# Flamingo block (RWKV attention and mixture of experts): other PSUM banks, another order of the slots, and low parts on another engine

## The edit

Gate gets two PSUM banks and up three, each released on its own (gate by silu, up by the product), where one pair of buffers of two banks was released by the product. The two banks for heads become one (`ps_h`). The lead of gate/up over down goes from 5 to 6 steps, the ring of hidden tiles from 6 to 7. The heads of a group's two pairs take slots 0 to 23 of a group with offsets of their own, in place of 7 slots apart. The keys of pair 2 and the statistics of pair 3 move ahead of the loop; the first group's routing moves into it. GpSimd makes 6 weight low parts in place of 3, and the first four wait (`sums_ready`) until VectorE begins a pair's reciprocals; the values of pair 1 move from GpSimd to VectorE. In a slot, VectorE does the product first. The low part of the products stays on VectorE.

```diff
...
-POOL_LOW = 3
+POOL_LOW = 6
...
-LEAD = 5
-HRING = 6
+LEAD = 6
+HRING = 7
...
-        ps_gu = ps("ps_gu", [P, 2, 2, GTOK])
+        ps_gate = ps("ps_gate", [P, 2, GTOK])
+        ps_up = ps("ps_up", [P, 3, GTOK])
         ps_acc = ps("ps_acc", [P, KH, GTOK])
-        ps_a = ps("ps_a", [P, GTOK])
-        ps_b = ps("ps_b", [P, GTOK])
-        ps_lg = ps_a[:, 0:BG * NE].rearrange("p (b e) -> p b e", e=NE)
+        ps_h = ps("ps_h", [P, GTOK])
+        ps_lg = ps_h[:, 0:BG * NE].rearrange("p (b e) -> p b e", e=NE)
         def keys_at(p):
-            return ps_acc[:, 0, :] if p == 1 else ps_a[:]
+            return {0: ps_up[:, 0, :], 1: ps_acc[:, 0, :], 2: ps_acc[:, 1, :]}.get(p, ps_h[:])
         def tail_at(p):
-            return ps_acc[:, 1, :] if p == 1 else ps_b[:]
+            return ps_up[:, 1, :] if p == 0 else ps_h[:]
...
-        def base(p):
-            return NJ * (p // 2) - 29 + 7 * (p % 2)
-
-        def stats_slot(p):
-            return base(p) - 3 if p % 2 == 0 else base(p - 1) + 2
-
-        def pair_at(m, off):
+        def base(g):
+            return NJ * g - 24 - LEAD
+
+        def pair_at(m, first, second):
             for p in range(PAIR, NP):
-                if base(p) + off == m:
+                if base(p // 2) + (second if p % 2 else first) == m:
                     return p
             return None
-        def stats_at(m):
-            for p in range(PAIR + 1, NP):
-                if stats_slot(p) == m:
-                    return p
-            return None
-
         def routed_at(m, off):
-            g = (m - off) // NJ
-            return g if (m - off) % NJ == 0 and 1 <= g < NG else None
+            at = m - off + LEAD
+            return at // NJ if at % NJ == 0 and 0 <= at // NJ < NG else None
...
+                    act_route_exp(act, g)
+                if (p := pair_at(m, 1, 8)) is not None and p > 2:
+                    act_exp(act, p)
+                if (g := routed_at(m, 3)) is not None:
+                    act_comb(act, g)
+                if m + LEAD < NU:
+                    act_silu(act, m + LEAD)
                 if 0 <= m + 1 < NU:
                     act_high(act, m + 1)
-                if 4 <= m + 9 < NJ:
-                    weight_high(act, m + 9)
-                if m == -3:
-                    act_comb(act, 0)
-                if (g := routed_at(m, -5)) is not None:
-                    act_route_exp(act, g)
-                if (g := routed_at(m, -3)) is not None:
-                    act_comb(act, g)
-                if (p := stats_at(m - 2)) is not None:
+                if (p := pair_at(m, -1, 0)) is not None and p > 3:
                     act_norm1(act, p)
-                if (p := pair_at(m, 3)) is not None:
-                    act_exp(act, p)
-                if (p := pair_at(m, 12)) is not None:
+                if (p := pair_at(m, 12, 21)) is not None:
                     act_norm2(act, p)
-                if (p := pair_at(m, 14)) is not None:
+                if (p := pair_at(m, 13, 22)) is not None:
                     act_x_high(act, p)
-                if m + LEAD < NU:
-                    act_silu(act, m + LEAD)
+                if POOL_LOW <= m + 10 < NJ:
+                    weight_high(act, m + 10)
...
-            pool_values(pool, 1)
-            for j in range(POOL_LOW):
-                pool_weight_low(pool, j)
+
+            pool.wait_ge(sums_ready, 1)
+            pool_weight_low(pool, 0)
+            pool_weight_low(pool, 1)
             pool_rsqrt(pool, ve2, rs2, 0, var2_ready, rs2_ready)
+            pool.wait_ge(sums_ready, 2)
+            pool_weight_low(pool, 2)
+            pool_weight_low(pool, 3)
             pool_rsqrt(pool, ve1, rs1, 2, var1_ready, rs1_ready)
             pool_rsqrt(pool, ve2, rs2, 1, var2_ready, rs2_ready)
+            pool_rsqrt(pool, ve1, rs1, 3, var1_ready, rs1_ready)
+            pool_weight_low(pool, 4)
+            pool_weight_low(pool, 5)
...
+            if begun is not None:
+                nc.vector.sem_inc(begun, 1)
...
+            dve.wait_ge(up_done, n + 1)
             h = hidden[:, n % HRING, :]
-            nc.vector.tensor_tensor(h, h, ps_gu[:, n % 2, 1, :], ALU.mult).then_inc(prod_ready, 1)
+            nc.vector.tensor_tensor(h, h, ps_up[:, n % 3, :], ALU.mult).then_inc(prod_ready, 1)
...
+            dve_sums(dve, ch, 0, 0)
+            dve_sums(dve, ch, 0, 1)
+            dve_inverse(dve, ch, 0, sums_ready)
+            dve_inverse(dve, ch, 1)
+            dve_mix(dve, ch, 0)
+            dve_mix(dve, ch, 1)
+            dve_residual(dve, 0)
+            dve.wait_ge(x2_ready, 1)
             for kh in range(KH):
-                dve_sums(dve, ch, 0, kh)
-            for kh in range(KH):
-                dve_inverse(dve, ch, kh)
-            for kh in range(KH):
-                dve_mix(dve, ch, kh)
-            dve_residual(dve, 0)
-            dve.wait_ge(kv_ready, KH)
-            dve.wait_ge(x2_ready, 1)
-            dve_scan(dve, ch, 1, 0)
-            dve_scan(dve, ch, 1, 1)
+                dve_values(dve, ch, 1, kh)
+                dve_scan(dve, ch, 1, kh)
...
-            dve_inverse(dve, ch, 0)
+            dve_inverse(dve, ch, 0, sums_ready)
...
-            dve_weight_low(dve, 3)
+            dve_stats1(dve, ch, 3)
+            dve_shift1(dve, 3)
             dve_x_low(dve, 1)
-            dve_route_logits(dve, ch, 0)
-            dve_route_weights(dve, ch, 0)
             for m in range(-LEAD, NU):
-                if m >= 0 and m % NJ == 0 and m > 0:
+                if m > 0 and m % NJ == 0:
                     dve_evacuate(dve, m // NJ - 1)
+                if (g := routed_at(m, 0)) is not None:
+                    dve_route_logits(dve, ch, g)
+                if m + LEAD < NU:
+                    dve_prod(dve, m + LEAD)
                 if 0 <= m + 1 < NU:
                     dve_low(dve, m + 1)
-                if 0 <= m + 2 < NU:
-                    dve_h(dve, m + 2)
-                if m == -4:
-                    dve_route_spread(dve, ch, 0)
-                if POOL_LOW < m + 8 < NJ:
-                    dve_weight_low(dve, m + 8)
-                if (g := routed_at(m, -6)) is not None:
-                    dve_route_logits(dve, ch, g)
-                if (g := routed_at(m, -5)) is not None:
+                if (g := routed_at(m, 0)) is not None:
                     dve_route_weights(dve, ch, g)
-                if (g := routed_at(m, -4)) is not None:
+                if (g := routed_at(m, 1)) is not None:
                     dve_route_spread(dve, ch, g)
-                if (p := stats_at(m)) is not None:
+                if POOL_LOW <= m + 9 < NJ:
+                    dve_weight_low(dve, m + 9)
+                if (p := pair_at(m, -3, -2)) is not None and p > 3:
                     dve_stats1(dve, ch, p)
-                if (p := stats_at(m - 1)) is not None:
+                if (p := pair_at(m, -2, -1)) is not None and p > 3:
                     dve_shift1(dve, p)
-                if (p := pair_at(m, 4)) is not None:
+                if (p := pair_at(m, 11, 20)) is not None:
+                    dve_shift2(dve, p)
+                if (p := pair_at(m, 2, 9)) is not None:
                     dve_values(dve, ch, p, 0)
+                    dve_values(dve, ch, p, 1)
+                if (p := pair_at(m, 3, 11)) is not None:
                     dve_scan(dve, ch, p, 0)
-                    dve_values(dve, ch, p, 1)
-                if (p := pair_at(m, 5)) is not None:
+                if (p := pair_at(m, 4, 12)) is not None:
                     dve_scan(dve, ch, p, 1)
+                if (p := pair_at(m, 5, 13)) is not None:
                     dve_sums(dve, ch, p, 0)
-                if (p := pair_at(m, 6)) is not None:
                     dve_sums(dve, ch, p, 1)
+                if (p := pair_at(m, 6, 15)) is not None:
                     dve_inverse(dve, ch, 0)
-                if (p := pair_at(m, 7)) is not None:
+                if (p := pair_at(m, 7, 16)) is not None:
                     dve_inverse(dve, ch, 1)
-                if (p := pair_at(m, 8)) is not None:
+                if (p := pair_at(m, 8, 17)) is not None:
                     dve_mix(dve, ch, 0)
                     dve_mix(dve, ch, 1)
                     dve_residual(dve, p)
-                if (p := pair_at(m, 10)) is not None:
+                if (p := pair_at(m, 10, 19)) is not None:
                     dve_stats2(dve, ch, p)
-                if (p := pair_at(m, 11)) is not None:
-                    dve_shift2(dve, p)
-                if (p := pair_at(m, 15)) is not None:
+                if (p := pair_at(m, 14, 23)) is not None:
                     dve_x_low(dve, p)
-                if m + LEAD < NU:
-                    dve_prod(dve, m + LEAD)
+                if 0 <= m + 3 < NU:
+                    dve_h(dve, m + 3)
...
+            if p >= 3:
                 pe.wait_ge(below_ready, p // 2)
```

(131 more changed lines are left out.)

## The computation

```python
x = x + tanh(g_xattn) * wkv(layernorm(x), ctx)    # 16 batches of 128 tokens, 256 channels; per channel along time:
#   y_t = (A + exp(u + k_t) v_t) / (B + exp(u + k_t));  A, B decay by exp(-exp(time_decay)), add exp(k_t) v_t, exp(k_t)
h = layernorm(x)
c = routing(softmax(h @ gate.T))                  # top 8 of 32 experts, those under 0.05 dropped, renormalised
for e in range(32):                               # 96 hidden channels each
    acc += (silu(h @ Wg[e].T) * (h @ Wu[e].T)) @ Wd[e].T * c[:, e]
out = x + tanh(g_ffn) * acc
```

## Where the time went without the edit

| what | before |
|---|---|
| measured time, median of 3 (lowest to highest) | 456.47 us (454.71 to 457.18) |
| the profiled execution's own time; its span | 454.5 us; 452.7 us |
| busy: TensorE / VectorE / ScalarE / GpSimd | 398.5 / 326.1 / 184.0 / 21.9 us |
| first gate matmul starts | 41.80 us |
| TensorE and VectorE busy in 75 to 80 us | 2.13 and 4.93 of 5.00 us |
| the same in 112 to 120 us | 3.45 and 7.05 of 8.00 us |
| the same in 200 to 250 us | 50.00 and 35.99 of 50.00 us |
| GpSimd's three weight low parts | 12.64 to 19.29 us |

### Profiler output for the unedited kernel

One profiled execution on the slowest core, in us unless ns is written; L12 is line 12 of the kernel. 1 busy time (PEld: TensorE's weight loads), 2 busy tenths in 40 slices (PEclk: granted clock), 3 DMA queues, 4 the chain that ended last, 5 costly groups with the idle time before them and its releaser, 6 DMA issues.

```text
span 452.7 us, 5221 instructions
## 1 busy us (share of the span) xinstructions
PE 398.5 (88%) x1936; PEld 186.5 (41%) x1936; DVE 326.1 (72%) x614; ACT 184.0 (41%) x309; POOL 21.9 (5%) x32
## 2 busy tenths in 40 slices
PE   1015977898799999999999999999999999999995
PEld 1013532343344444444444444444444444444441
DVE  5996799789786769789646879699646665555444
ACT  5414663464254562362244563533335222222221
POOL 3701000000000000000000000000000000000000
PEclk9999999899899999999999999999999999999999
DMA  7801452232410001000000000000000010000001
GB/s 255 270 0 35 134 181 69 72 100 73 159 51 1 0 2 46 1 1 0 1 0 1 1 18 31 0 1 0 1 1 1 0 48 1 0 1 0 1 0 46
DMA packets 11448, 18.19 MB, mean 40 GB/s; under 512 B 1184, under 2 KB 7328, under 8 KB 11424
## 3 DMA queue, kind: packets, MB, share of 16 engines
q1 hardware_dynamic: 11136, 17.83, 11.9%
q10 hardware_dynamic: 288, 0.04, 0.0%
HBM read 15.77 MB, written 2.10 MB: 39 GB/s over the span
## 4 chain that ended last, share of the span: by engine, by line
PE 65%; DVE 27%; ACT 5%; issue 2%; DMA 1%; DVEq 0%; ACTq 0%
PE ps_gu L692 42%; PE ps_acc L704 19%; DVE G L452 5%; DVE G L442 3%; DVE h_lo L373 3%; DVE hidden L517 3%; DVE hidden L510 3%; DVE G L447 2%; DVE w_lo L504 2%; DVE G L456 1%; DVE F L435 1%; DVE xT L461 1%; PE ps_b L650 1%; ACT L264 1%; ACT L295 1%
## 5 line engine op out<-in xcount | busy, mean ns | idle before, releaser
L692 PE MATMUL ps_gu<-xn_hi,w_hi 128*128 128x512 f16 x384 | 147.3, 383 | 4.0 <-DVE hidden L510 3.9
L692 PE MATMUL ps_gu<-xn_lo,w_hi 128*128 128x512 f16 x384 | 147.1, 383 | 0.0
L692 PE MATMUL ps_gu<-xn_hi,w_lo 128*128 128x512 f16 x384 | 147.1, 383 | 0.0
L295 ACT ACTIVATE hidden<-ps_gu 128x512 f32<-128x512 f32 x96 | 57.3, 597 | 211.0 <-PE ps_gu L692 210.8
L510 DVE TENSOR_TENSOR hidden<-hidden,ps_gu 128x512 f32<-128x512 f32 x96 | 65.9, 686 | 106.0 <-ACT hidden L295 105.2
L704 PE MATMUL ps_acc<-h_hi,w_hi 128*128 128x512 f16 x192 | 72.8, 379 | 1.1 <-DVE h_lo L373 1.0
L704 PE MATMUL ps_acc<-h_lo,w_hi 128*128 128x512 f16 x192 | 72.8, 379 | 0.0
L704 PE MATMUL ps_acc<-h_hi,w_lo 128*128 128x512 f16 x192 | 72.8, 379 | 0.0
L373 DVE TENSOR_TENSOR h_lo<-hidden,h_hi 128x512 f16<-128x512 f32 x96 | 65.7, 685 | 2.1 <-ACT h_hi L302 2.1
L302 ACT CAST h_hi<-hidden 128x512 f16<-128x512 f32 x96 | 58.7, 611 | 19.2 <-DVE hidden L517 17.6
L517 DVE TENSOR_TENSOR hidden<-hidden,comb 128x512 f32<-128x512 f32 x96 | 65.8, 685 | 0.0
(11 more groups left out here) (93 smaller groups left out, 225.9 us busy)
## 6 DMA issues: line engine op xcount, KB each, us to landing
w_stage<-in_weights SPq DMA_DIRECT2D x24, 384.0 KB, 3.0
x_nat<-in_x SPq DMA_DIRECT2D x8, 256.0 KB, 4.5
ctxT<-in_ctx SPq DMA_DIRECT2D x8, 256.0 KB, 5.5
xT<-in_xt SPq DMA_DIRECT2D x8, 256.0 KB, 5.9
out_y<-xT SPq DMA_DIRECT2D x8, 256.0 KB, 2.1
gate_w<-in_gate ACTq DMA_DIRECT2D x1, 32.0 KB, 2.9
par<-in_params ACTq DMA_DIRECT2D x1, 4.0 KB, 2.4
```

The lines of the kernel that those rows point to most:

```text
L295: nc.scalar.activation(hidden[:, n % HRING, :], ps_gu[:, n % 2, 0, :], ACT.Silu, scale=GU_UNSCALE).then_inc(silu_ready, 1)
L692: last = nc.tensor.matmul(ps_gu[:, n % 2, gu, :], w[:, j, col], xx[:, kh, tok], start=(kh == 0 and i == 0), stop=(kh == KH - 1 and i == 2))
```

## Expected

The prediction took the work after the start as bound by TensorE, with its own work unchanged. From 456.5 us it took 11 us of loop waits and 2 us at the start, giving 443.5 us, range 438 to 450.

## On the chip

Change in run time: -3.2%.

After the change the kernel takes 441.19 us (440.85 to 441.68, 4 runs), against 455.65 us for the kernel before on the same chip: ratio 0.968, 95% interval 0.9647 to 0.9714, 14.5 us less.

What follows compares the result with a forecast made beforehand.

Steps and rivals of the forecast that it cites:

- the placing of the heads: Heads in VectorE's slots: spreading them evens VectorE's load, against late residuals, most of the 15.4 us of TensorE waits.
- The loop term: From 45 us on: of TensorE's 15.4 us of waits, 11 us come back and about 4 stay.
- The reason given for what stays: While only gate/up runs (2.6 us slots), VectorE owes routing, products and the second pair's work at once; about 4 us stay.
- The step that failed: In the loop: up's third bank and the earlier product loosen TensorE's second wait, 3.9 us; no separate gain given.
- Low parts to GpSimd: Three weight low parts leave VectorE, as part of its relief in the loop; no separate gain given.
- The start: Before the first gate matmul: gating GpSimd gives 2.5 us, moved values cost 2 x 0.42 us; about 2 us earlier.
- The added statistics of pair 3: At the start: the added statistics of the fourth pair fit into a wait for ScalarE; no cost counted.
- The rival: One head bank makes TensorE wait for VectorE nine more times, 2.6 us each: 23 us added, 466.5 us; chance of slower 0.07.

## Review

### Why the prediction was right, and which terms were mis-sized

The forecast was 443.5 us in a range of 438 to 450; the measured 441.2 us lies in it, and the kernel became faster, as forecast.

**Main cause: the placing of the heads, as forecast.** In the kernel before, VectorE had a pair's scan, sums and reciprocals in five consecutive slots of the first group, on top of everything else, and wrote residuals late: TensorE stood 10.5 us ahead of the transposes of residuals. The kernel before with the heads' new slots and nothing else of the change took 440.0 us in place of 455.6, and its stretch from the first gate to the last down matmul shrank by 16.2 us (406.6 to 390.4). With the heads as dense as before and merely a slot more between residual and transposes, it took 451.5 us, and 13.7 of the 15.4 us of waits stayed, 8.7 of them for products: most of the gain is the spacing, not the slack. Not all of it is VectorE's load: with that slot more, 2.9 us of the waits ended, by the trace's times, with the low part of the first pair's norm, which is made from the bank that the second pair's transposes write: the pairs follow only seven slots apart. How the gain divides between the load and this bank, and between the two pairs, was not tried.

**The loop term, 11 of the 15.4 us of waits, came out nearly right by luck: two errors cancelled.** The waits gave back 8.3 us (15.4 to 7.1). Another 2.8 us came from the clock, which the forecast had left out: matmuls started 0.43 us apart in place of 0.216 for a while, which cost 4.0 us before and 1.2 us after; 2.7 us of the difference lay behind the two longest waits before (4.0 and 4.7 us). The whole stretch shrank by 12.2 us; 1.1 us of that is in neither sum.

**The reason given for what stays was wrong.** The forecast let 4 us stay, for a VectorE overloaded while only gate/up matmuls run. From 45 us to the first down matmul TensorE waited 0.3 us. 7.1 us stay in all, and 4.7 of them lie at the group boundaries (three waits for the last norm's low part, 2.4 us, two for the evacuation, 2.3 us), where VectorE is not full: from 140 to 400 us it is busy for 184.8 of 260 us.

**The step that failed: that the earlier product and up's third bank loosen the wait for the product.** That wait, 3.9 us before, is gone after, but neither of the two took it away: with the heads' slots alone it was 2.4 us, and with everything in the change but the separate banks and the new order it was 0.2 us. And the order cost time: the kernel after with only the order in a slot put back (product last on VectorE, silu last on ScalarE) took 434.5 us, 6.7 less, and its waits in the loop were 1.2 us in all. Put first, the product makes VectorE wait for the up matmuls of the same slot, with the slot's other work behind it: 0.78 us of such a wait stood ahead of the last norm's low part, for which TensorE then waited 0.83 us; such a wait stands at three group boundaries, and the evacuation is late in the same way. The third bank and the separate release were worth nothing in the old order: without them the kernel took 434.3 us. With the product first they were not tried. The part of the order that costs (VectorE's, or ScalarE's) was not tried apart either; the trace shows it on VectorE's queue.

**Low parts to GpSimd: no gain in the time.** The forecast named them as relief for VectorE. With parts 3 to 5 back on VectorE the kernel took 440.9 us, the same: the loop took 0.5 us more, and the start was shorter.

**The start, 2 us forecast, measured 1.3 us.** The sums did fall from 3.99 to 1.54 us, and ScalarE had the high part of pair 1's second norm ready 2.3 us earlier. But VectorE took up its low part only 1.7 us earlier: a shift of pair 3 ahead of it took 1.58 us in place of 0.15, as GpSimd's ungated fifth low part began just before it (0.6 us lost), and the logits of pair 0, moved behind pair 1's norm, took 0.3 us more ahead of the first gate matmul. The added statistics of pair 3 were to fit into a wait for ScalarE; beside that low part they did not. With parts 3 to 5 back on VectorE the shift took 0.16 us, and VectorE then still waited 0.77 us for ScalarE. The cause of the slow sums is shown: with GpSimd not held back they took 3.99 us again, and the kernel 445.0 us.

**The rival, TensorE waiting for the one head bank, did not come about.** It was priced at 23 us. In the two runs with the order in a slot put back the same single bank serves keys, tails, logits and routing weights, and TensorE waits for none of them after the first gate matmul.

**What of the change gives what, in all:** from the first gate to the last down matmul the heads' slots give 16.2 us (406.6 to 390.4), and the rest but the order 2.3 us (to 388.1), of which lead, routing slots and GpSimd's low parts were not tried apart; the order in a slot takes back 6.3 us (to 394.4). Holding GpSimd's low parts back until VectorE is at its reciprocals keeps the start from being 3.9 us later.

### What to carry to other kernels

Find the stretch in which the other engine is full while TensorE stands, and place that engine's work by when it is needed, evenly, with room between the last read of a shared bank and its next write; that moved 16 us here without removing work. In an in-order queue, put what waits for this slot's results last and what the next slot needs first: an engine that is busy 74% of the time still held TensorE up for almost 5 us through order alone. When a change has several parts, undo them one at a time even if the whole is a gain: here one part cost 6.7 us of the others' gain.

### What the runs showed of the hardware

GpSimd's low part and VectorE's sums slow each other: two sums took 3.99 us in place of 1.54, and a low part 2.2 us on average (6.65 for three, before) in place of 1.62. A reciprocal is not slowed (3.54 us for two, with GpSimd working or not). A 128x2 operation that takes 0.15 us took 1.58 us when a low part of 1.64 us had just begun, so it seems to have stood until GpSimd was done (both end within 0.01 us of each other), not to have shared with it. The Trainium skill, page SBUF — State Buffer, section Who interferes with whom, says that a VectorE instruction with two SBUF inputs contends with a GpSimd instruction that reads SBUF, that the port pair they share is an exclusive lock on which the order of issue decides who blocks, and that a VectorE instruction with at most one SBUF input, outside the two-port modes, does not contend. The traces agree: the sums and the shift have two tensor inputs in SBUF, the reciprocal one.

Long waits cost more than their length: in the kernel before, behind TensorE's 4.0 us wait that ends at 81 us, the clock granted from 81.2 to 85.0 us was 0.61 of full speed, and behind the 4.7 us wait that ends at 116.5 us it was 0.50 from 116.6 to 119.6 us. Shorter ones did not: the waits after the change, none longer than 1.2 us, left it at 1.00 in every window shown, and in the profiled run with one slot more between residual and transposes so did two waits of 3.0 and 2.9 us.
